# Six of sixteen head DMAs moved to GpSimd's queue, and the second halves' values, residual and norm moved one or two blocks later

## What was changed

GpSimd issues the head DMAs of heads 0 to 5 itself, behind the power of the second norm, on a semaphore of its own; SyncE issues the other ten. TensorE and VectorE wait for both. The power of the second norm comes after both expansions instead of between them. The value product of each second half moves one block later, its transposes and residual two blocks later, and the second norm one block later, ahead of the other steps of its block.

```diff
+POOL_HEADS = 6
-VALUES_AT = {LAST_BLOCK[_u] + 1 + LAG: _u for _u in range(TILES - 1)}
+VALUES_AT = {LAST_BLOCK[_u] + 1 + LAG + _u % 2: _u for _u in range(TILES - 1)}
...
-    for _i, _job_step in ((0, (_j, VALUES_T, 2 * _j + 1)), (3, (_j, LN2_T, None)), (4, (_j, GATE, None)),
+    for _i, _job_step in ((2, (_j, VALUES_T, 2 * _j + 1)), (3, (_j, LN2_T, None)), (4, (_j, GATE, None)),
...
-NORM_AT = {n - 1: j for n in range(BLOCKS) for j, step, u in TILE_AT[n] if step == LN2_T}
+NORM_AT = {n: j for n in range(BLOCKS) for j, step, u in TILE_AT[n] if step == LN2_T}
...
             def diagonal(b):                                   # SyncE
                 sp.wait_ge(prep_copied, copied_count(b, Q_T))
-                for h in range(H):
-                    rows = slice(DH * h, DH * (h + 1))
-                    sp.dma_start(q_mix[rows, b % 2, h // HALF, :, :, h % HALF, :].rearrange("p s g r -> p (s g) r"),
-                                 qT[rows, :, :].rearrange("p s (g r) -> p (s g) r", r=ROWS)
-                                 ).then_inc(diagonal_loaded, 16)
+                for h in range(POOL_HEADS, H):
+                    sp.dma_start(*head_operands(b, h)).then_inc(diagonal_loaded, 16)
...
+            def diagonal(b):                                   # GpSimd
+
+                pool.wait_ge(prep_copied, copied_count(b, Q_T))
+                for h in range(POOL_HEADS):
+                    pool.dma_start(*head_operands(b, h)).then_inc(pool_diagonal_loaded, 16)
...
                 expand(2 * b)
                 if b == 1:
                     heads(1, 0)
-                else:
-                    power(b - 2)
                 expand(2 * b + 1)
                 if b == 1:
                     heads(1, 1)
                     first_power(2, 4, TILES)
+                else:
+                    power(b - 2)
+                    diagonal(b)
...
-                        pe.wait_ge(diagonal_loaded, 16 * H * (b - 1))
+                        pe.wait_ge(diagonal_loaded, 16 * (H - POOL_HEADS) * (b - 1))
+                        pe.wait_ge(pool_diagonal_loaded, 16 * POOL_HEADS * (b - 1))
...
+                if n in NORM_AT:
+                    norm2(NORM_AT[n])
                 for j, step, u in TILE_AT[n]:
                     tile_out(j, step, u)
-                if n in NORM_AT:
-                    norm2(NORM_AT[n])
```

More of the change, by code:

```diff
@@ L455, in heads_operands, with head_operands @@
                     mask.unsqueeze(1).unsqueeze(3).to_broadcast(shape))
+        def head_operands(b, h):
+            rows = slice(DH * h, DH * (h + 1))
+            return (q_mix[rows, b % 2, h // HALF, :, :, h % HALF, :].rearrange("p s g r -> p (s g) r"),
+                    qT[rows, :, :].rearrange("p s (g r) -> p (s g) r", r=ROWS))
         def rows_operands(b, i, half):
@@ L517, in build @@
         diagonal_loaded = sem("diagonal_loaded")
+        pool_diagonal_loaded = sem("pool_diagonal_loaded")
         first_scored = sem("first_scored")
@@ L1268, in prep_out @@
                     elif b:
-                        dve.wait_ge(diagonal_loaded, 16 * H * (b - 2))
+                        dve.wait_ge(diagonal_loaded, 16 * (H - POOL_HEADS) * (b - 2))
+                        dve.wait_ge(pool_diagonal_loaded, 16 * POOL_HEADS * (b - 2))
                     dve.tensor_copy(qT[:, :, :].rearrange("p s n -> p (s n)"), src[:, 0:S]).then_inc(prep_copied, 1)
```

## The computation

```python
# x, ctx: (4, 256, 128); H = 16, dh = 8; E = 8, hidden 256, TOP_K = 2
q = layernorm(x) @ Wq.T + bq ; k = ctx @ Wk.T + bk ; v = ctx @ Wv.T + bv
attn = (q k^T + skew(q Er^T)) / sqrt(dh)       # per head, causal mask
x = x + softmax(attn) @ v
y = layernorm(x)
g = softmax(y @ gate), cut to its two largest and divided by their sum
h = relu(y @ W1[e] + b1[e])
x = x + sum over e of g[e] * (h @ W2[e] + b2[e])
```

## Baseline

| what | value |
|---|---|
| median of three runs | 178.34 us |
| the profiled execution | 179.91 us, its span 177.7 us |
| busy share: TensorE, VectorE, ScalarE, GpSimd | 88%, 66%, 55%, 38% |
| mean granted clock of TensorE | 0.981 |
| start of the scores of blocks 11, 12, 13, 14 | 46.69, 48.81, 52.44, 56.67 us |
| start of the scores of blocks 16, 18, 20, 21 | 63.57, 70.97, 75.32, 78.94 us |
| start of the scores of blocks 22, 23, 24 | 83.17, 86.73, 95.10 us |
| the last head DMA is issued at | 92.6 us |
| idle time of the value products (L893) behind the attention copy (L1338) | 1.7 us in all |
| first slot load of GpSimd (L716) | 108.07 us |

### Its profile

How to read it: one execution, slowest core, us unless ns; L and a number is a source line. 1 busy time by engine, 2 the same in 40 slices (tenths; PEclk the granted TensorE clock), 3 DMA queues, 4 the chain that set the end, 5 groups by cost and what they waited for, 6 DMA issues and landing times.

```text
span 177.7 us, 4785 instructions
## 1 busy us (share of the span) xinstructions
PE 157.0 (88%) x1755; PEld 130.7 (74%) x1755; DVE 118.0 (66%) x392; ACT 98.0 (55%) x266; POOL 66.8 (38%) x68
## 2 busy tenths in 40 slices
PE   6779789998979998979935997988899999999993
PEld 3457568777767787867735876657799989889992
DVE  2598964766975786975781689884569635736632
ACT  2556685974288974288951255558253545334440
POOL 8159599420460000486026007777401005740000
PEclk9999999999999999999995699999999999999999
DMA  5989999996951199997117998984121221111110
GB/s 129 266 213 227 219 197 213 223 227 157 347 123 15 11 210 261 249 212 138 26 13 165 244 231 246 282 280 137 44 64 30 59 71 34 46 44 33 31 30 30
DMA packets 37671, 25.67 MB, mean 144 GB/s; under 512 B 16528, under 2 KB 33824, under 8 KB 37520
## 3 DMA queue, kind: packets, MB, share of 16 engines
q1 hardware_dynamic: 36064, 22.59, 54.6%
q0 software_dynamic: 992, 2.03, 4.4%
q10 hardware_dynamic: 592, 0.74, 1.4%
HBM read 11.59 MB, written 4.13 MB: 88 GB/s over the span
## 4 chain that ended last, share of the span: by engine, by line
PE 61%; DVE 22%; issue 7%; ACT 5%; DMA 2%; POOL 1%; SPq 0%; DVEq 0%; POOLq 0%
PE sc L843 11%; PE pt L873 8%; PE sc L1028 8%; PE sc L1013 8%; PE tile_ps L893 6%; DVE probsT L1330 5%; PE sc L959 4%; PE pt L973 4%; ACT probs L1154 3%; PE prep_ps L806 3%; DMA wqkv<-in_wqkv 2%; DVE neg_max L1312 2%; DVE q_sb L1282 1%; PE tile_ps L905 1%; POOL q_expand L673 1%
## 5 line engine op out<-in xcount | busy, mean ns | idle before, releaser
L1154 ACT ACTIVATE probs<-sc,neg_max 128x32 f32<-128x32 f32 (+7 forms) x128 | 39.5, 375 | 33.9 <-DVE neg_max L1316 20.9
L843 PE MATMUL sc<-windows,q_mix 128*64 128x128 f32 (+7 forms) x512 | 42.0, 304 | 6.3 <-issue 5.7
L843 PEld LDWEIGHTS sc<-windows,q_mix 128*64 128x64 f32 x512 | 27.4, 142 | 14.6 <-issue 9.9
L1330 DVE COPY probsT<-pt 128x512 f32<-128x512 f32 (+3 forms) x48 | 24.3, 507 | 11.9 <-PE pt L873 10.6
L873 PE MATMUL pt<-wide,probs 128*128 128x128 f32 (+3 forms) x172 | 26.6, 289 | 2.9 <-ACT probs L1154 2.9
L673 POOL TENSOR_TENSOR q_expand<-q_sb,wide 128x512 f32<-128x512 f32 x14 | 15.4, 1124 | 36.4 <-DVE v_one L1275 31.4
L873 PEld LDWEIGHTS pt<-wide,probs 128*128 128x128 f32 (+3 forms) x172 | 18.6, 135 | 8.5 <-ACT probs L1154 4.5
L1191 ACT ACTIVATE hT<-sc,packed 128x256 f32<-128x256 f32 x32 | 13.4, 471 | 16.8 <-PE sc L1013 16.8
L1316 DVE TENSOR_REDUCE neg_max<-sc 128x4 f32<-128x128 f32 (+7 forms) x32 | 16.0, 501 | 5.3 <-PE sc L852 4.6
L1529 DVE SCALAR_TENSOR_TENSOR x<-sc,gates,x 128x128 f32<-128x128 f32 x32 | 9.7, 346 | 14.1 <-PE sc L1028 14.1
L1028 PEld LDWEIGHTS sc<-packed,hT 128*128 128x128 f32 x128 | 16.7, 191 | 1.0 <-ACT hT L1191 0.2
(11 more groups left out here) (186 smaller groups left out, 248.7 us busy)
## 6 DMA issues: line engine op xcount, KB each, us to landing
packed<-in_packed SPq DMA_DIRECT2D x4, 514.0 KB, 7.8
windows<-kT SPq DMA_DIRECT2D x8, 256.0 KB
slot_in<-zeros SPq DMA_DIRECT2D x1, 2048.0 KB, 8.0
q_mix<-in_packed SPq DMA_DIRECT2D x7, 257.0 KB, 3.1
windows<-kT SPq DMA_DIRECT2D x8, 224.0 KB, 6.8
windows<-kT SPq DMA_DIRECT2D x8, 192.0 KB, 5.7
windows<-in_er SPq DMA_DIRECT2D x2, 672.0 KB, 9.5
windows<-in_packed SPq DMA_DIRECT2D x5, 257.0 KB, 3.3
```

Source lines behind the costliest of these rows:

```text
L843: pe.matmul(sc[n % 2][HP * half:HP * (half + 1), g, 0:keys], q_mix[:, b % 2, half, s, group, :, :].rearrange("p h r -> p (h r)"), windows[ ...
L1154: last = act.activation(probs[:, n % 3, g * pitch(n):g * pitch(n) + keys], sc[n % 2][:, g, 0:keys], ACT.Exp, bias=neg_max[:, n % 4, g:g + 1])
L1330: last = dve.tensor_copy(out, src)
```

## Forecast, written ahead of the run

It took TensorE's order of blocks and, where the change acts, batch 3's sixteen head DMAs as the bound. Terms 3.2 + 1.3 + 1.5 - 1.3 - 1.5 = 3.2 us saved; forecast 174.9 us, range 171.8 to 179.5.

## Measured

Run time went down by 3.4%.

The kernel after takes 173.01 us (median of four runs, 172.19 to 175.77), against 179.35 us of the kernel before on the same chip. The ratio is 0.9663, with a 95% interval of 0.9558 to 0.9769: about 6.0 us less. Ratios leave out runs that fell into a slower state (over 1.5% above the fastest of the same kernel, here the one of 175.77 us), so they differ a little from those of the medians. The profiled execution took 173.58 us, with a span of 171.4 us and a mean granted clock of 1.00.

The account below looks back on a forecast made before the run.

Parts of the forecast that it names:

- The term for block 24: Ahead of block 24: with ten heads on SyncE and six on GpSimd, block 24 starts 3.2 us sooner.
- up to one more: Batch 3's SyncE work, freed earlier in batch 2, may also start earlier: up to one us more, outside the sum.
- The loss at block 16: Batch 2: GpSimd's six heads from about 55 land near 65, while block 16 started at 63.57: minus 1.3 us.
- the way to a slower kernel: A head DMA costs GpSimd twice an indirect one; batch 2 stalls 9 us at block 16: about 186 us; slower 0.13.
- The clock: Behind block 24's idle time: less idle time should keep more of TensorE's granted clock, gaining about 1.3 us.
- The later places: Values no longer wait for the attention copy, plus 1.5 us; TensorE waits three times for the second norm, minus 1.5.
- Slot loads: At the slot loads: they start no later than before, so nothing is lost there.

## Review

### Why the prediction was right in direction and range, and about half the size

The change made the kernel faster by 6.0 us (173.01 against 179.35, ratio 0.9663); the prediction was 174.9 us, within 171.8 to 179.5, from a sum of 3.2 us, which taken from 178.34 gives 175.1. The way was right, the sizes of most terms weren't. In the profiled executions the time behind the start, where alone the code differs, fell by 7.36 us (140.60 to 133.24), over twice the sum; a start that was 1.06 us longer in the kernel after hides a part of it. That the time still lies in the range is in part luck.

**The main cause.** SyncE issues the sixteen head DMAs of a batch one after the other, 11.8 to 13.1 us of its queue, between the key copies of other blocks. In the kernel before, the last head of batch 3 was issued at 92.6 us, and TensorE stood idle 4.74 us ahead of block 24. With six heads moved to GpSimd and the values, residual and norm left in their old places, the stretch from block 16 to block 24 took 26.87 us in place of 31.53, and the whole 174.65 us, 0.9712 of the kernel before (180.12 us beside it). With the later values and norms but all heads on SyncE, the idle time was 4.84 us and the whole 0.9938 of before. The Trainium skill, page "DMA: Bandwidth & Descriptors", section "Rules for kernel authors", says that spreading DMAs over the issuing engines does nothing for bandwidth, as they share the same DMA engines, and only saves the issue time of a queue. The trace agrees that issue time is what was saved: a head is 8 KB and holds the queue for about 0.74 us, so six hold it for 4.4 us. The DMA engines' busy share in blocks 16 to 24 rose from 0.77 to 0.89, in a stretch that is 5.70 us shorter.

**The term for block 24: 3.2 us predicted, the whole idle time of 4.74 us found.** The prediction let SyncE's ten heads begin at 80.19 as before, to end at 88.4, and GpSimd's six at 1.27 us each, to end at 89.3 and land near 92. Both were wrong. The power of the second norm, behind which GpSimd's come, ran at 79.02, not 81. GpSimd's six took 4.05 us, 0.68 us each; the price came from indirect DMAs, which follow each other every 1.27 us, and a plain one of the same engine costs about half. And SyncE began at 77.14 us, since it had been freed earlier in batch 2. The prediction knew this second effect but gave it "up to one more" outside the sum. Either effect is by itself enough for nearly the whole wait: with batch 2 alone split, SyncE came to batch 3's heads 10.43 us behind block 16 in place of 16.62, and sixteen heads in its queue caused no wait; with batch 3 alone split, 0.31 us of wait was left. The two halves overlap and must not be added. In the kernel after, SyncE gained less: it came to batch 3's heads 13.82 us behind block 16, where with the old places it was 10.76, as its ten key copies took 12.01 us in place of 10.26. No run shows what slows them; there was time enough, as the last head was issued 3.8 us ahead of block 24.

**The loss at block 16: 1.3 us predicted, none found.** It rested on the same 1.27 us. GpSimd issued batch 2's six heads from 54.06 to 58.35 us, 5 us ahead of block 16 at 63.32. For the same reason the way to a slower kernel, twice the price of an indirect DMA, did not come about.

**The clock: 1.3 us predicted, 2.07 us found.** The 1.3 us had no working behind it, and was for a wait made shorter by 3.2 us; the wait went altogether. With the idle time of the kernel before filled by twenty matmuls on zeros, block 24 started as late as before (31.64 us behind block 16), the granted clock stayed at 1.00 and the stretch behind it, to the first transposes of the routed slots, took 22.64 us in place of 24.71.

**What came back: missing from the prediction.** The idle time had a use: VectorE did the first table of the routed slots in it. Without it that work lies behind block 24 (VectorE busy 21.32 us there with six heads moved and the old places, 19.23 with the filled wait, at the same clock), and the first maxima of block 24 come 2.49 us behind its start in place of 0.76. The stretch takes 1.12 us more (23.76 in place of 22.64); that the table is the reason is read from these times, as no run moved it alone. The sum for the six heads holds: 4.74 of idle time and 2.07 of clock, less 1.12, is 5.69; the two stretches lost 31.53 - 26.87 + 24.71 - 23.76 = 5.61.

**The later places: predicted to gain 1.5 and lose 1.5, found to gain 2.0 net.** The 2.0 are from the stretches of single profiled executions; the times of the whole kernel with and without the later places, 0.9663 and 0.9712 of before, have intervals that overlap. The waits for the attention copy went (1.7 us), and the waits for the second norm cost 2.1, not 1.5. What was overlooked is that the residual had also delayed VectorE's maxima and so the exponents and ScalarE's copies into `q_mix`: two waits of TensorE of 0.42 and 0.56 us in each of batches 1 and 2, of which 0.19 us is left in batch 1, while in batch 2 one of 0.55 us is new in the same block. In the kernel before, VectorE takes the first maxima of block 11, whose scores start at 46.69, only behind the attention copy and the residual:

```profile
47.43 0.25 DVE L1337 RECIPROCAL inv_sum<-tile_ps 128x16 f32<-128x16 f32 x1
...
48.98 0.42 DVE L1312 TENSOR_REDUCE neg_max<-sc 128x2 f32<-128x256 f32 x1
```

and in the kernel after, where they start at 46.33, ahead of them:

```profile
47.44 0.41 DVE L1326 TENSOR_REDUCE neg_max<-sc 128x2 f32<-128x256 f32 x1
...
51.60 0.26 DVE L1351 RECIPROCAL inv_sum<-tile_ps 128x16 f32<-128x16 f32 x1 [0.18 <-PE tile_ps L918]
```

With six heads moved in both kernels, the later places took blocks 8 to 16 from 26.67 to 25.16 us and 16 to 24 from 26.87 to 25.83; behind block 24 they lost 0.32 and in the last stretch 0.23. That the exponents are the link is read from the waits that vanished; no run isolated it.

**Slot loads: "nothing is lost there" missed by a little.** The first slot load starts at 105.19 us, behind a power that now waits for the later residual (104.28). It is earlier than before, 108.07, but TensorE comes 6.6 us sooner. The chain that ended last in the kernel after shows it:

```profile
103.96 0.18 DVE var_eps L1360
104.18 0.09 issue
104.31 0.69 POOL rstd L698
...
114.05 5.30 DMA ctxT<-slot_in,row_at
119.34 0.04 issue
119.39 0.44 PE sc L959 x2
```

Eight slot loads in turn now stand between the residual and TensorE's slot transposes. The last of them cost TensorE a wait of 0.55 us. With six heads moved and the old places it waited 0.44 us at the same place for an attention copy, and the last stretch was 0.23 us shorter.

### What to carry to other kernels

Many small DMAs in one queue are priced by that queue's issue time, and the delay is carried on to everything issued later in it; look for the earliest place where the queue falls behind, and don't add up two remedies that each remove the same wait. A wait is worth its idle time plus what the lower clock behind it costs, less what other engines finished in it: fill it with matmuls on zeros to measure the clock's part alone. And time a plain DMA of an engine by a plain one, not by an indirect one.

### What was not expected of the hardware

GpSimd issued a plain DMA of 8 KB, 8 partitions of 256 pieces of 32 bytes in all, in 0.68 to 0.72 us; its indirect DMAs in the kernel after lasted 0.94 to 1.09 us and followed each other every 1.24 to 1.40 us. SyncE needed 0.74 us for the same plain DMA, and up to 0.89 us while DMA traffic was dense (8.89 us for ten, from 81.14). Behind the 4.74 us idle of the kernel before, which ended at 95.10, TensorE's granted clock was 0.50 until 100.50, the lower of its two levels (1.2 GHz), and from 102.70 it was 1.00 again; with the idle time filled by matmuls it stayed at 1.00.
